# Flamingo cross attention and top-8 experts: where TensorE's early full-tile job stands in a step of the attention pipeline

**Profile.** The page is one execution under the profiler, slowest core; times in us unless marked ns, Lnnn a source line. Parts: engine busy times, 40 slices in busy tenths (PEclk is TensorE's granted clock), DMA queues, the critical chain, the costliest instruction groups (busy, mean ns, idle before and its releaser), DMA issues. The chain is left out here.

```text
span 393.1 us, 9403 instructions
## 1 busy us (share of the span) xinstructions
PE 301.2 (77%) x3194; PEld 238.7 (61%) x3194; DVE 216.2 (55%) x569; ACT 168.8 (43%) x367; POOL 180.4 (46%) x212
## 2 busy tenths in 40 slices
PE   4579998899999999999989342019999999994000
PEld 1334676686878777878768221009999999993000
DVE  4425455465958867686732243005656656662497
ACT  2531456566667657666643112003544555553000
POOL 6660450025363586616170437712666666576000
PEclk9999999999999999999985555558999999998555
DMA  7999999999722012304040017879899777732995
GB/s 214 369 401 386 282 224 219 277 384 382 233 82 83 23 62 103 142 3 156 10 149 7 29 64 229 287 249 351 295 386 376 242 236 230 224 119 94 361 424 176
DMA packets 54167, 84.13 MB, mean 214 GB/s; under 512 B 5730, under 2 KB 48075, under 8 KB 53104
## 3 DMA queue, kind: packets, MB, share of 16 engines
q1 hardware_dynamic: 46960, 64.44, 51.5%
q0 software_dynamic: 7168, 19.17, 13.0%
HBM read 42.41 MB, written 42.99 MB: 217 GB/s over the span
## 5 line engine op out<-in xcount | busy, mean ns | idle before, releaser
L896 DVE TENSOR_REDUCE qp<-psS 128x4 f32<-128x1024 f32 x64 | 78.3, 1224 | 53.0 <-PE psS L568 52.3
L1198 POOL DMA_INDIRECT slots<-rows,idx x64 | 63.3, 989 | 53.3 <-DVE idx L994 29.0
L764 ACT ACTIVATE probs<-psST 128x1024 f32<-128x1024 f32 x64 | 65.6, 1025 | 46.1 <-PE psST L584 46.0
L1260 POOL DMA_INDIRECT terms<-ye,xe x64 | 62.2, 972 | 42.4 <-issue 39.9
L584 PE MATMUL psST<-qq,kbd 32*128 32x128 f32 x1024 | 77.7, 291 | 1.9 <-issue 1.5
L568 PE MATMUL psS<-kbd,qq 32*128 32x512 f32 x256 | 76.6, 686 | 2.0 <-ACT kbd L753 2.0
L584 PEld LDWEIGHTS psST<-qq,kbd 32*128 32x128 f32 x1024 | 65.5, 193 | 11.6 <-issue 9.1
L676 PE MATMUL psS<-wgu,xeT 128*128 (+1 forms) x256 | 53.7, 333 | 0.1
L669 PE MATMUL psS<-identf,xe 128*128 128x128 f32 x128 | 25.6, 284 | 21.6 <-DMA xe<-slots 21.6
L676 PEld LDWEIGHTS psS<-wgu,xeT 128*128 128x128 f32 x256 | 41.5, 196 | 0.5 <-DVE xeT L1065 0.5
L669 PEld LDWEIGHTS psS<-identf,xe 128*128 128x128 f32 x128 | 24.7, 196 | 25.0 <-issue 21.9
(11 more groups left out here) (163 smaller groups left out, 378.0 us busy)
## 6 DMA issues: line engine op xcount, KB each, us to landing
slots<-zrow SPq DMA_DIRECT2D x1, 12288.0 KB, 37.8
xe<-slots SPq DMA_DIRECT2D x64, 192.0 KB, 3.6
wgu<-in_L_ffn_gate_up_proj SPq DMA_DIRECT2D x24, 384.0 KB
terms<-zrow SPq DMA_DIRECT2D x8, 1024.0 KB, 10.6
fin<-terms SPq DMA_DIRECT2D x8, 1024.0 KB, 12.6
wd<-in_L_ffn_down_proj SPq DMA_DIRECT2D x4, 1536.0 KB, 23.8
wgu<-in_L_ffn_gate_up_proj SPq DMA_DIRECT2D x2, 1536.0 KB, 14.2
slots<-rows,idx POOLq DMA_INDIRECT x64
```

Of the source, the lines that this page charges most:

```text
L764: act.activation(probs[:, n % 2, p * 4 * N:(p + 1) * 4 * N], psST[:], ACT.Exp, scale=SCALE).then_inc(exp_done, 1)
L896: dve.tensor_reduce(qp[:, b % 2, t, :].rearrange("p (h r) -> p h r", r=HROWS)[:, first:first + 4, HD], psS[p][:].rearrange("p (h k) -> p h ...
L1198: pool.indirect_dma_start(out=slots, out_offset=bass.IndirectOffsetOnAxis(ap=idx[:, u % 2, n:n + 1], axis=0), in_=rows[:, u % 2, :], in_of ...
L1260: pool.indirect_dma_start(out=terms, out_offset=bass.IndirectOffsetOnAxis(ap=xe[:, e % RING, ID + e:ID + e + 1].bitcast(U32), axis=0), in_ ...
```

**Starting point.**

| what | value |
|---|---|
| time, median of 3 | 396.19 us (390.09 to 396.97) |
| profiled execution, its own time | 394.92 us |
| its span | 393.1 us |
| PE busy (matmul) | 301.2 us, 77% |
| DVE busy | 216.2 us, 55% |
| POOL busy | 180.4 us, 46% |
| ACT busy | 168.8 us, 43% |

**Task.**

```python
# x (4,256,256), ctx (4,256,128), pos (4,256,2); 32 heads of 8; 64 experts, top 8, 128 rows each
q = (layernorm(x) @ Wq).reshape(b, n, 32, 8)
k, v = split(ctx @ Wkv)
q, k = apply_axial_rope(q, pos), apply_axial_rope(k, pos)
w = softmax(einsum('bqhd,bkhd->bhqk', q, k) / sqrt(8))
x = x + tanh(g_xattn) * (einsum('bhqk,bkhd->bqhd', w, v).reshape(...) @ Wout + bout)
h = layernorm(x)
topw, topi = top_k(softmax(h @ router_weight.T), 8)      # weights normalised to sum 1
# each expert takes its rows (up to 128): silu(g) * u, down projection
x = x + tanh(g_ffn) * sum_k(topw * expert[topi](h))
```

**Change tried.** In each step of PE, the first jobs move from ahead of `logits(new, 1)` to behind `shifted(mid, 0)`. In each step of ACT, the copies of the first jobs move from ahead of the exponential of the second half to behind it. Everything else stays: jobs, banks, buffers and semaphores.

```diff
--- before.py
+++ after.py
@@ -618,12 +618,12 @@
                     shifted(mid, 1)
                 if old is not None:
                     pv(old)
-                for job in first_jobs(n):
-                    do(*job)
                 if new is not None:
                     logits(new, 1)
                 if mid is not None:
                     shifted(mid, 0)
+                for job in first_jobs(n):
+                    do(*job)
                 if old is not None:
                     ot(old)
                 if n <= ITEMS:
@@ -780,10 +780,10 @@
                     expo(mid, 1)
                 if old is not None:
                     evac_ot(old)
+                if mid is not None:
+                    expo(mid, 0)
                 for job in first_jobs(n):
                     do(*job)
-                if mid is not None:
-                    expo(mid, 0)
                 if n <= ITEMS:
                     do("TT", n)
                 for job in second_jobs(n):
```

**After the run.** The kernel now needs 3.3% more time.

| | before | after |
|---|---|---|
| first comparison, median | 393.98 us (390.09 to 396.97, 4 runs) | 404.3 us (403.0 to 406.62, 4 runs) |
| ratio of it | | 1.0331, 95% interval 1.0254 to 1.0409 |
| second comparison, on one chip, median | 396.92 us (392.73 to 398.92, 11 runs) | 404.05 us (397.3 to 408.45, 6 runs) |
| ratio of it | | 1.012, 95% interval 1.0033 to 1.0207 |
| all runs of the study, median | 396.3 us (32 runs) | 404.3 us (10 runs) |

The change makes the kernel slower: by over 2% in the first comparison, by a difference clear of noise but perhaps within 2% in the second.

What follows compares the result with a forecast made beforehand. PE's nearly gapless instruction stream was taken to set the attention steps' pace. 7 x 1.0 + 2 x 1.5 + 0.7 (kv steps and the tail) - 1.5 gave about +9 us on 396.2: 405 us, range 399 to 410.

Steps and rivals of the forecast that it cites:

- the steps with two jobs: Attention steps where a second job also uses bank psX: 7 x 1.0 + 2 x 1.5 + 0.7 us (kv steps and tail).
- The second job's wait: PE idles until psX is copied behind the exponential: 1.0 us at g=1, g=5 and g=0, 1.5 at g=2.
- The gain of an earlier exponential: Second-half exponential no longer behind the first job: 0.4 us per step in about four steps without second job, -1.5 us.
- The kv steps: Attention steps with kv jobs: loss of 0 to 0.2 us each, since the exponential bounded them already.
- The exponential in front of the copy: On ACT, psX's copy stands behind the exponential; at g=1 PE's second group begins 1.0 us later.
- The way to the other side: Most steps 0.4 us shorter, second jobs hidden in POOL and DVE waits: 392 us; faster by over 2% had chance 0.04.

**Why the prediction was right, and where its steps missed.**

**The cause.** In a step with two jobs in bank psX, the second job on PE may start only when ACT has copied the first one's result. Before, PE did the first job ahead of the second group of logits, and ACT copied it while PE worked on these logits, when ACT had nothing else. After, the job comes behind them and its copy behind an exponential of 1.02 us, and too little is left on PE to hide either. In steps 8 to 32 PE waits 10.5 us for such copies, where it waited for none before (about 0.7 of it, in step 9, is a stall of another kind), and these steps take 11.3 us more. With the first jobs late only in the 14 steps that have a second job, steps 8 to 32 took 11.0 us more than before; with them late only in the other six, the kernel was 0.8% faster (388.8 against 391.4 us).

**The predicted time**, 405 us with a range of 399 to 410, held the measured 404.3. It was reckoned as +9 on 396.2; all runs taken together moved from 396.3 to 404.3, the profiled pair by 10.0. The first ratio, 1.033, and the second, 1.012, lie on either side of that. The closeness is in part luck. The prediction put 10.7 us on the steps with two jobs and took off 1.5 for the lone ones; in the traces the first came to 12.1 us (a stall of some 0.7 us in step 9 included) and the second to 3.3, and the two misses nearly cancel.

**The second job's wait**, predicted at 1.0 us at g=1 and g=5 and g=0 and 1.5 at g=2, was taken to be the whole loss of its step. The step lengths came out near it, 0.96, 0.98, 0.82 and 1.63 us more in steps 17, 21, 24 and 18, but the waits themselves are shorter: 0.63, 0.65, 0.65 and 1.18. **What the prediction put at nothing** is the other work that the first job did in its old place: it filled the time in which the second half of the shifted logits waits for the step's first exponential. With the job gone from there, logits and shifted logits in mid-step take 1.44 us instead of 1.10 in most of these steps (at g=0 1.92 instead of 1.26 and 1.48), 5.0 us over steps 8 to 32. As PE now comes later to the next step, its first shifted logits find their exponential done, where they used to start up to 0.97 us behind the logits, and that gives 5.0 us back. These two terms cancel, which was luck too. The gain of an earlier exponential was predicted for lone steps alone; most of it came behind steps with two jobs.

**The kv steps** (g=3 and 4, with kv0 or kv1 as first job), predicted to lose 0 to 0.2 us since the last exponential bounded them already, took 0.1 more in batch 2 and 0.2 to 0.3 in batch 1. Each has a new wait of 0.41 us and a pair longer by 0.34, and the pair at the head of the step behind it is shorter by 0.6 to 0.8: that is the predicted reason, with a loss beside it.

The Trainium skill, "PSUM — Partial Sum Buffer", section "Engine vs sequencer instructions", says that ScalarE's queue is strictly first in, first out. The trace agrees: in step 17 the input of the copy of xT was complete at 125.59 us, and the copy began at 125.91, when the exponential ahead of it in program order was ending.

**The exponential in front of the copy** was named as the reason for the wait, and it is between a third and two thirds of it. With half of that exponential left out the waits for the bank shrank by 0.3 to 0.4 us in all steps that had 0.6 us or more; in step 17 the rest, 0.35 us, stayed, because then the job's own lateness held the bank. With ACT's order put back and only PE's jobs late, step 32 came 8.5 us late, as with the whole change (8.3); with only ACT's copies late it came 23.3 us late. Either move alone already costs all or more, so what counts is that the first job's matmuls and its copy no longer lie under other work, and not the exponential by itself.

**The gain was there, but mostly for another reason.** Predicted: 0.4 us by an earlier exponential in about four of the six steps whose first job stands alone, 1.5 us. Steps 4 and 8 gave 0.70 and 0.65 us in this way. The larger part, 2.55 us up to step 4, comes mostly from steps 0 and 1, which have no exponential. The two groups of logits use different rows of the array. With a full-tile job between them they run one after the other; before, the timeline of step 0 shows

```profile
24.36 2.07 PE L568 MATMUL psS<-kbd,qq 32*128 32x512 f32 x4 [1.99 <-ACT kbd L753]
...
26.36 0.69 PE L502 MATMUL psX<-identf,ctxall 128*128 128x128 f32 x2
...
26.98 2.08 PE L568 MATMUL psS<-kbd,qq 32*128 32x512 f32 x4
```

and after, all eight matmuls take the time of four:

```profile
24.48 2.09 PE L568 MATMUL psS<-kbd,qq 32*128 32x512 f32 x8 [1.99 <-ACT kbd L753]
...
26.50 0.69 PE L502 MATMUL psX<-identf,ctxall 128*128 128x128 f32 x2
```

The clock is not the reason, as the transposes of L502 take 0.69 us in both. By the logits of step 2 the new order is 2.3 us ahead. From the first logits to step 4, the three kernels in which the lone jobs kept their place on PE took 23.5 to 23.6 us, and the five executions in which these jobs were late there 19.8 to 21.9. The Trainium skill, "TensorEngine Tiling (Array Packing)", Key Properties, says that different tiles can execute in parallel; these rows agree.

**A lone job can still block PE**, which the prediction did not see: it counted only steps with a second job as costly. Step 26 has none, and took 0.64 us more, because its KK feeds the next step's logits, and these wait 1.23 us for the copies:

```profile
179.39 0.83 ACT L753 ACTIVATE kbd<-psX,parity 128x256 f32<-128x256 f32 x2
...
180.32 0.70 PE L568 MATMUL psS<-kbd,qq 32*128 32x512 f32 x2 [1.23 <-ACT kbd L753]
```

**The way to the other side**, that exponentials in time shorten most steps while second jobs fall into waits for POOL and DVE that exist anyway, came in its first half only, with the 5.0 us above. There was little to fall into: before, PE waited 1.9 us in all for DVE's rows in these steps.

**Open.** How much of a timed difference the clock of the last steps makes was not isolated by a run of its own. The terms of the pairs are read from the traces; no run changed them alone. Giving the second job a bank of its own was not tried.

**What to carry to other kernels.**

Before moving a job within an engine's order, list who must empty its output and what that engine does meanwhile, and also what the job itself covers where it stands: the old place may be where the copy ran for free under other work, and where the job filled a wait of its own engine. A single bank shared by two jobs of a step makes the first one's production and copy a serial part of the step; here the first job belonged well ahead of the second. Where no second user follows and nothing in the next step reads the result, the late place was free or better here; split such a change by that condition before judging it whole.

**What the runs showed of the hardware.**

TensorE's clock made larger differences between executions than this change's best part. In the tail steps 33 and 34 (206 to 226 us, the 21st to 23rd slice of the page before) the profiled execution before had a granted clock of 0.50, the lower level of 1.2 GHz, and they took 8.26 and 11.52 us; with the lone jobs late it was 0.80 in the mean, and they took 4.68 and 10.63. In both, PE had waited about 1.0 us for rows in step 31 shortly before. With the lone jobs late, PE stood still in step 6 for 2.27 us with no wait that the profile shows, and the clock of the 5 us from 60 us on was 0.51; the kernel before, after a gap of 1.47 us at the same place, kept 1.00. The four transposes of xn took 0.74 us at 125 us, at the full level, and 1.13 at 31 us, where the profile of the kernel after shows 0.50.

Logits and shifted logits run side by side when both may start. Eight matmuls of L584 then start 0.02 us behind two of L568, and both whole groups take 1.10 us. Where the shifted logits had to wait for an exponential, the same work took longer: in step 5 of the kernel before they started 0.97 us behind, and the pair took 2.06. None of this shows as a wait, as PE counts as busy with the first group meanwhile. The same section of the Tiling page of the Trainium skill says that changing the tiling mode drains TensorE. The new order has one such change fewer in a step, and no run here shows what one costs.

The granted clock of the early part must be read with care: the profile before shows 1.00 from 20 to 50 us and the one after 0.72, yet up to 38 us single transposes (L526) take 0.42 to 0.47 us in both, against 0.27 later.
